# Statistics by quarters, K tiles side by side, and y added by DMA in a fused attention and feed-forward kernel

### What is the reference?

```python
def _ln(x): ...   # (x - mean) / sqrt(var + 1e-5) over H = 4096
x = L0_attn_x                                   # (4, 2048, 4096) f32
qkv = _ln(x) @ Wqkv + bqkv                      # q, k, v of 1024 columns, one head
attn = softmax(q @ k.T / 32) @ v
x = x + _ln(attn @ Wo + bo)                     # called y here
t = _ln(x)
h = relu(t @ up_w) ** 2                         # 8192 wide
routed = ((t @ fc1_w) @ expert_w * sum(top_k(t @ gate_w, 2))) @ fc2_w
x = x + _ln(layernorm(h @ down_w + routed, gamma, beta))
```

### What does the change do?

The first statistics wait for the ones alone; the other constants are waited for later. Those of block 3 follow its quarters as they land. Its first four K tiles run side by side in four banks, each subtracted eighth of x being used for all four. Block 0 is loaded ahead of the weight tile that waits for a free slot; its sums and squares, and block 1's squares, are placed sooner, and block 0's statistics matmuls ahead of V. In the last stage y goes to the output at once, and seven of the eight rows are added to it by accumulating DMAs of the GpSimd queue instead of by VectorE; row 7 is added by VectorE. Row buffers go from three to four.

```diff
-            load_x(3, p).then_inc(x_ld[3], 16)
+            load_x(3, p).then_inc(x3_ld[p], 16)
         load_w1(4)
-        load_w1(5)
         for p in range(4):
             load_x(0, p).then_inc(x_ld[0], 16)
-        for n in range(6, 10):
+        for n in range(5, 10):
...
+        g.wait_ge(y_st[0], 64)
+        g.wait_ge(y_st[1], 64)
+        for i in range(7):
+            for u in range(2):
+                f = slice(2048 * u, 2048 * u + 2048)
+                g.wait_ge(w_rdy, 2 * i + u + 1)
+                g.dma_start(out_d[i, :, f], pt[i % 4][:, f], accum_op=ALU.add).then_inc(o_st[i % 4], 16)
...
             if bi > 0:
                 t.wait_ge(st_var, bi)
+            if bi > 1:
                 t.wait_ge(x_ld[b], 64)
             for p in range(4):
-                if bi == 0:
-                    t.wait_ge(x2_ld[p], 16)
+                if bi < 2:
+                    t.wait_ge((x2_ld if bi == 0 else x3_ld)[p], 16)
...
-        t.wait_ge(s_cst, 64)
+        t.wait_ge(s_one, 16)
         stats(0, 2)
         for dc in range(4):
             t.wait_ge(w1_ld[dc], 16)
             kq_group(o_koth(dc, 2), w1[dc], xc[2], 0 if dc == 0 else None)
         stats(1, 3)
-        for dc in range(4):
-            kq_group(o_koth(dc, 3), w1[dc], xc[3], 1 if dc == 0 else None)
+        banks = [bank_of(o_koth(dc, 3)) for dc in range(4)]
+        for p in range(8):
+            t.wait_ge(xc_rdy, 8 + p + 1)
+            for dc in range(4):
+                for c in range(4 * p, 4 * p + 4):
+                    mm = t.matmul(psp[:, banks[dc]], w1[dc][:, 128 * c:128 * c + 128], xc[3][:, c],
+                                  start=(c == 0), stop=(c == 31))
+                if p == 7:
+                    mm.then_inc(qkv_mm, 1)
+        t.wait_ge(s_cst, 48)
         for dc in range(4, 8):
             t.wait_ge(w1_ld[dc % 5], 16 * (dc // 5 + 1))
             kq_group(o_koth(dc, 2), w1[dc % 5], xc[2])
             kq_group(o_koth(dc, 3), w1[dc % 5], xc[3])
         r_columns((2, 3), 2)
         t.wait_ge(s_onf, 16)
+        own_stats(2)
         for j in range(4):
             n0, n1 = 8 + 2 * j, 9 + 2 * j
             t.wait_ge(w1_ld[n0 % 5], 16 * (n0 // 5 + 1))
             for b in (2, 3):
                 for tc in range(4):
                     v_group(o_voth(j, b, tc), w1[n0 % 5], w1[n1 % 5], xc[b], tc)
-                if j == 0 and b == 3:
...
-                    own_stats(2)
-                if j == 3 and b == 2:
+                if j == 2 and b == 2:
                     own_stats(3)
...
-            if dc == 6:
-                own_sums(0, 1)
-            if dc == 7:
-                own_squares(0, range(4, 8))
+            if dc < 6:
+                own_sums(0, dc - 4)
+            else:
+                own_squares(0, range(8 * dc - 44, 8 * dc - 40))
             kq_evict(o_koth(dc, 3), Ko[:, dc, 512:1024], 3)
             if dc == 5:
-                own_sums(0, 0)
+                own_squares(0, range(0, 4))
             if dc == 6:
-                own_squares(0, range(0, 4))
+                own_squares(0, range(8, 12))
         v.wait_ge(rc_mm, 1)
         v.tensor_copy(rcol[:, 0:8], psp[:, 2, 0:8]).then_inc(rc_cp, 1)
-        own_squares(0, range(8, 16))
...
         def z_row(i):
+            def times_gamma(u):
+                f = slice(2048 * u, 2048 * u + 2048)
+                return v.scalar_tensor_tensor(pt[i % 4][:, f], pt[i % 4][:, f], e(i, 2), gam[:, f],
+                                              ALU.subtract, ALU.mult)
+
             v.wait_ge(vv_ev, 8 * i + 8)
             v.reduce_sum(e(i, 0), sv1[:, i], axis=AX.X)
+            v.drain()
+            v.tensor_scalar_mul(e(i, 2), e(i, 0), 1.0 / H)
+            v.drain()
+            v.tensor_mul(e(i, 3), e(i, 2), e(i, 2))
             v.wait_ge(v_sq, 4 * i + 4)
             v.reduce_sum(e(i, 1), sv2[:, i], axis=AX.X)
-            v.drain()
-            v.tensor_scalar_mul(e(i, 2), e(i, 0), 1.0 / H)
-            v.drain()
-            v.tensor_mul(e(i, 3), e(i, 2), e(i, 2))
             v.drain()
             v.scalar_tensor_tensor(e(i, 4), e(i, 1), 1.0 / H, e(i, 3),
                                    ALU.mult, ALU.subtract).then_inc(v_var, 1)
             if i == 0:
                 v.wait_ge(g_ld, 16)
                 v.wait_ge(b_ld, 16)
+            times_gamma(0).then_inc(z_gam, 1)
+            times_gamma(1).then_inc(z_gam, 1)
...
+                v.wait_ge(z_gam, 2 * i + u + 1)
+                v.scalar_tensor_tensor(pt[i % 4][:, f], pt[i % 4][:, f], e(i, 6), bet[:, f],
                                        ALU.mult, ALU.add, accum_out=zs1[:, i, u:u + 1]).then_inc(z_rdy, 1)
...
         def z_stats(i):
             v.wait_ge(z_rdy, 2 * i + 2)
             v.reduce_sum(e(i, 7), zs1[:, i], axis=AX.X)
+            v.drain()
+            v.tensor_scalar_mul(e(i, 9), e(i, 7), 1.0 / H)
+            v.drain()
+            v.tensor_mul(e(i, 10), e(i, 9), e(i, 9))
             v.wait_ge(z_sq, 2 * i + 2)
             v.reduce_sum(e(i, 8), zs2[:, i], axis=AX.X)
             v.drain()
-            v.tensor_scalar_mul(e(i, 9), e(i, 7), 1.0 / H)
-            v.drain()
-            v.tensor_mul(e(i, 10), e(i, 9), e(i, 9))
-            v.drain()
             v.scalar_tensor_tensor(e(i, 11), e(i, 8), 1.0 / H, e(i, 10),
                                    ALU.mult, ALU.subtract).then_inc(z_var, 1)
...
+        def z_coef(i):
             v.wait_ge(z_sd, i + 1)
             v.reciprocal(e(i, 13), e(i, 12))
...
-                v_evict(i, range(4, 6))
+                v_evict(i, range(4, 5))
             if i > 0:
-                add_y(i - 1)
+                z_coef(i - 1)
             if i < 8:
-                v_evict(i, range(6, 8))
+                v_evict(i, range(5, 8))
+        v.wait_ge(yb_ld, 16)
+        for u in range(2):
+            f = slice(2048 * u, 2048 * u + 2048)
+            v.wait_ge(w_rdy, 14 + u + 1)
+            v.tensor_add(pt[3][:, f], pt[3][:, f], pt[0][:, f]).then_inc(o_add, 1)
...
-                    if j == 1 and b == 2 and tc == 0:
+                    if j == 0 and b == 2 and tc == 0:
                         own_sd(0)
-                    if j == 2:
-                        own_square(1, 8 * (b - 2) + 2 * tc)
-                        own_square(1, 8 * (b - 2) + 2 * tc + 1)
+                    if j == 1 and b == 3 or j == 2 and b == 2:
+                        own_square(1, 8 * (j - 1) + 2 * tc)
+                        own_square(1, 8 * (j - 1) + 2 * tc + 1)
...
-            y.dma_start(y_d[i], xs[i % 2][:]).then_inc(y_st[i % 2], 16)
+            y.dma_start(out_d[i], xs[i % 2][:]).then_inc(y_st[i % 2], 16)
...
+        load_pt(2)
         for tc in range(8):
             y.wait_ge(pb_st[tc], 128)
-        load_y(0)
-        load_pt(2)
-        for i in range(8):
-            for u in range(2):
-                f = slice(2048 * u, 2048 * u + 2048)
-                y.wait_ge(o_add, 2 * i + u + 1)
-                y.dma_start(out_d[i, :, f], pt[i % 3][:, f]).then_inc(o_st[i % 3], 16)
-            if i < 7:
-                load_y(i + 1)
-            if i < 5:
-                y.wait_ge(o_st[i % 3], 32 * (i // 3 + 1))
-                load_pt(i + 3)
-        for s in range(3):
-            y.wait_ge(o_st[s], 32 * (3 if s < 2 else 2))
+        load_pt(3)
+        for i in range(4):
+            y.wait_ge(o_st[i], 32)
+            load_pt(i + 4)
+        y.wait_ge(o_st[0], 64)
+        y.wait_ge(y_st[1], 64)
+        y.dma_start(pt[0][:], out_d[7]).then_inc(yb_ld, 16)
+        for u in range(2):
+            f = slice(2048 * u, 2048 * u + 2048)
+            y.wait_ge(o_add, u + 1)
+            y.wait_ge(yb_ld, 16)
+            y.dma_start(out_d[7, :, f], pt[3][:, f]).then_inc(o_st7, 16)
```

More of the change, by code:

```diff
@@ L119, in build_program @@
     out_d = nc.dram_tensor("out", [8, 128, H], F32, kind="ExternalOutput")
-    y_d = nc.dram_tensor("y_d", [8, 128, H], F32, kind="Internal")
     pa_d = nc.dram_tensor("pa_d", [8, 128, H], F32, kind="Internal")
@@ L161, in build_program @@
     wc = [at(f"wc{k}", [128, H], BF16, (8 * k if k < 8 else 144 + 8 * (k - 8)) * KB) for k in range(10)]
-    pt = [at(f"pt{s}", [128, H], F32, o * KB) for s, o in enumerate((80, 96, 64))]
+    pt = [at(f"pt{s}", [128, H], F32, o * KB) for s, o in enumerate((80, 96, 64, 160))]
     gam = at("gam", [128, H], F32, 176 * KB)
     bet = at("bet", [128, H], F32, 192 * KB)
-    yb = at("yb", [128, H], F32, 160 * KB)
     junk2 = [at(f"junk2_{k}", [128, 2048], BF16, (112 + 8 * k) * KB) for k in range(2)]
@@ L222, in build_program @@
     x2_ld = [sem(f"x2_ld{p}") for p in range(4)]
+    x3_ld = [sem(f"x3_ld{p}") for p in range(4)]
+    s_one = sem("s_one")
     w1_ld = [sem(f"w1_ld{s}") for s in range(5)]
@@ L243, in build_program @@
     pb_st = [sem(f"pb_st{s}") for s in range(8)]
-    pt_ld = [sem(f"pt_ld{s}") for s in range(3)]
+    pt_ld = [sem(f"pt_ld{s}") for s in range(4)]
     g_ld, b_ld, yb_ld = sem("g_ld"), sem("b_ld"), sem("yb_ld")
```

(73 more changed lines are left out.)

### Where does the old version spend its time?

How to read it: one execution, slowest core, us unless ns; L and a number is a source line. 1 busy time by engine, 2 the same in 40 slices (tenths; PEclk the granted TensorE clock), 3 DMA queues, 4 the chain that set the end, 5 groups by cost and what they waited for, 6 DMA issues and landing times.

```text
span 3418.0 us, 37844 instructions; the slowest of 8 cores (3400.3 to 3418.0 us)
## 1 busy us (share of the span) xinstructions
PE 3220.0 (94%) x16184; PEld 1557.6 (46%) x16184; DVE 661.0 (19%) x1049; ACT 483.0 (14%) x703; POOL 124.5 (4%) x239
## 2 busy tenths in 40 slices
PE   6889999999889999999999999999999999989974
PEld 2367446844444444444444444444444444434431
DVE  3378100043610011000000000000000000111387
ACT  2123100124630000000000000000100000000155
POOL 0000000000000000000000000000000000000000
PEclk9999999999999999999999999999999999999997
DMA  9583663514673334433435544455544445997674
GB/s 159 88 132 56 102 103 62 79 17 158 222 148 62 74 74 79 81 75 74 74 74 103 105 100 99 99 101 105 127 74 74 76 79 104 194 202 199 207 282 197
DMA packets 69718, 386.51 MB, mean 113 GB/s; under 512 B 8112, under 2 KB 8496, under 8 KB 34096
## 3 DMA queue, kind: packets, MB, share of 16 engines
q0 software_dynamic: 33840, 243.35, 41.4%
q1 hardware_dynamic: 35712, 140.73, 12.0%
HBM read 560.28 MB, written 67.11 MB: 184 GB/s over the span
## 4 chain that ended last, share of the span: by engine, by line
PE 81%; DMA 7%; DVE 4%; ACT 3%; issue 3%; DVEq 1%; SPq 0%; ACTq 0%; POOLq 0%
PE psp L564 36%; PE psp L640 23%; PE psp L386 9%; PE psp L395 6%; DMA pb_d<-stb 5%; PE psp L686 3%; PE psp L513 2%; PE psp L492 2%; DVE xc L705 1%; DVE xs L861 1%; ACT ob L1094 1%; DMA bet<-bet_d 1%; DVEq L725 1%; DVE pt L952 1%; DMA cs<-cst 1%
## 5 line engine op out<-in xcount | busy, mean ns | idle before, releaser
L564 PE MATMUL psp<-hid,wf 128*128 128x512 bf16 x5120 | 1110.9, 380 | 6.6 <-DMA wf<-Wf 5.5
L640 PE MATMUL psp<-wf,hb 128*128 128x512 bf16 x3456 | 757.4, 382 | 27.9 <-DVE stb L914 26.3
L564 PEld LDWEIGHTS psp<-hid,wf 128*128 128x128 bf16 x5120 | 501.8, 98 | 613.8 <-issue 13.6
L640 PEld LDWEIGHTS psp<-wf,hb 128*128 128x128 bf16 x3456 | 339.7, 98 | 444.3 <-issue 43.6
L905 DVE TENSOR_TENSOR hb<-rl 128x512 bf16<-128x512 bf16 x128 | 54.5, 426 | 1494.9 <-ACT rl L1121 1494.9
L386 PE MATMUL psp<-xc,w 128*128 128x512 bf16 x1024 | 231.9, 388 | 16.3 <-DVE xc L705 16.3
L640 PE MATMUL psp<-wf,moe 128*128 128x512 bf16 x1024 | 222.3, 379 | 1.6 <-DVE hb L905 1.6
L1121 ACT ACTIVATE rl<-psp 128x512 bf16<-128x512 f32 x128 | 76.4, 597 | 918.4 <-PE psp L564 918.4
L686 PE MATMUL psp<-wc,hb 128*128 128x512 bf16 x640 | 149.3, 398 | 27.0 <-DVE pt L925 27.0
L386 PEld LDWEIGHTS psp<-xc,w 128*128 128x128 bf16 x1024 | 100.4, 99 | 147.5 <-issue 33.4
L640 PEld LDWEIGHTS psp<-wf,moe 128*128 128x128 bf16 x1024 | 100.1, 98 | 122.7 <-issue 2.1
(11 more groups left out here) (142 smaller groups left out, 1499.7 us busy)
## 6 DMA issues: line engine op xcount, KB each, us to landing
wf<-Wup POOLq DMA_DIRECT2D x64, 1024.0 KB, 8.4
wf<-Wf POOLq DMA_DIRECT2D x32, 1024.0 KB, 8.8
wf<-WdA POOLq DMA_DIRECT2D x32, 1024.0 KB, 9.1
xc<-xb POOLq DMA_DIRECT2D x16, 1024.0 KB, 33.6
xs<-xn SPq DMA_DIRECT2D x8, 2048.0 KB, 9.7
y_d<-xs SPq DMA_DIRECT2D x8, 2048.0 KB, 7.7
pa_d<-sta SPq DMA_DIRECT2D x64, 256.0 KB, 8.2
stb<-pa_d SPq DMA_DIRECT2D x64, 256.0 KB, 5.9
```

The source lines that it names most:

```text
L564: mm = t.matmul(psp[:, f % 4], w[:, 128 * c:128 * c + 128], x[:, c] if nk == 32 else x[:, c, 512 * h:512 * h + 512], start=(c == 0), stop= ...
L640: mm = t.matmul(psp[:, tc], src[:, c, 128 * tc:128 * tc + 128], w[:, 512 * k:512 * k + 512], start=(is_start and k == 0), stop=(is_stop an ...
```

### How long did it take before?

| what | value |
|---|---|
| median of 3 runs (lowest to highest) | 3428.92 us (3421.43 to 3429.48) |
| profiled execution: time, span of its slowest core | 3419.53 us, 3418.0 us |
| TensorE, VectorE, ScalarE busy in the span | 94%, 19%, 14% |
| TensorE busy in 40 to 60, 100 to 120, 200 to 230, 290 to 320 us | 11.08 of 20, 12.03 of 20, 19.97 of 30, 23.12 of 30 us |
| granted clock in the same stretches | 0.77, 0.74, 0.91, 0.83 |
| last stage, from 3214 us: TensorE (L686) busy, idle before it | 149.3 us, 27.0 us, all behind VectorE's L925 |
| last stage: VectorE's addition of y (L979) | 16 instructions of 2288 ns |
| DMA bytes moved in 20 to 80 us, in 100 to 120 us | 168 to 171 GB/s, 0 |

### What did the forecast say?

With TensorE busy 94% of the span, time could be won only in the opening (7 + 6 + 14 - 7, about 20 us) and the last 200 us (4 us over the rows): 3404 us predicted, range 3386 to 3419.

### What happened to the run time?

Run time went down by 0.6%.

The changed kernel took 3399.43 to 3406.43 us where the kernel before took 3418.77 to 3429.48 us: a ratio of 0.994, with a 95% interval from 0.9918 to 0.9963. Of 3428.5 us that is 20.6 us less, between 12.7 and 28.1 us. These are the times of the three of nine executions of the changed kernel, and of the six of eight of the kernel before, that no long stretch at a lower granted clock drew out; the profiled execution of the changed kernel is not among them (0.80 on cores 0, 1, 6 and 7 up to the first Q tile, a span of 3505.1 us), so each stage is read from a core that ran it undisturbed, and the core is named.

What follows compares the result with a forecast made beforehand.

Steps and rivals of the forecast that it cites:

- The first statistics, released by the ones alone, end 7 us sooner: Opening: statistics no longer wait for a constant landing at 20.9 us but follow x's quarters, ending about 7 us sooner.
- Four K tiles side by side are worth 9 us, less 3 us for the half clock: Block 3's first K tiles: 16 matmuls follow each subtraction, TensorE sets the pace; about 9 us, less some 3 us.
- Sums placed sooner remove 14 us of waiting in V, and new waits cost 7: V groups: most of 14.1 us waiting for ScalarE's evictions goes; new stalls, 6 to 9 us and another, counted as 7.
- The removed addition is worth little, since a row's loop runs through ScalarE: Last stage: looks like 4.5 us a row, but ScalarE's scalings and squares leave only about 0.5 us to win.
- The order of the small operations: Last stage, row statistics: taking the mean ahead of the wait for the squares wins 0.4 us.
- the four squares: Last stage, ScalarE: a row's four squares take some 4.7 us, behind two scalings of some 4.2 us.
- Accumulating DMAs cost nothing while 1 MB takes less than 12 us: Last stage: if 1 MB takes 20 us instead, the fourteen accumulating DMAs set the end, near 3500 us; slower, chance 0.06.
- The sum of the opening: Up to the first Q tile: 7 + 6 + 14 - 7, about 20 us won.
- that of the last stage: Rows of the last stage: 0.5 us from the addition and 0.4 us from the earlier mean, 4 us over the rows.

### Why was the prediction right?

The time fell by 20.6 us (12.7 to 28.1) where about 24 were forecast, and the main cause is the opening: with the opening's edits alone in the kernel before the time fell to 0.9948 of it, 17.8 us of 3422.4, and the first Q tile started 17.4 us sooner. The new last stage alone shortened its rows by 8.6 us in the trace, though the removed additions had taken VectorE 32 us; its whole time, 0.9993 of before (8.6 us less to 3.8 us more), does not resolve that. The steps of the forecast, one by one:

- *The first statistics, released by the ones alone, end 7 us sooner.* Little more than half of that. With the opening's edits alone the first K matmul moved from 46.24 to 42.62 us on core 5, 3.6 us (4.4 us as the median of the cores). The release came as forecast, but the last quarter of x was in use only at 32.8 us, and its sums ended 6.6 us later, at 39.5 us. The lead was then kept (106.68 to 102.89 us at the next block).
- *Four K tiles side by side are worth 9 us, less 3 us for the half clock.* About right. From block 3's first K matmul to the end of K were 92.4 us before and 85.3 us with the opening alone, 7.1 us on core 5 (7.9 us as the median of the cores); with the tiles put back in turn the whole change needed 92.3 and 94.0 us. The 128 matmuls took some 30 us, where at the later pace of 0.2165 us (55.42 us for 256) they would have taken 27.7 us: the granted clock of the changed kernel was 0.83 from 100 to 120 us and 1.00 from 120 to 140 us on that core.
- *Sums placed sooner remove 14 us of waiting in V, and new waits cost 7.* The removed waits were right, 15.3 us on core 5, the ScalarE part of it 12.5 us. The new ones were mis-sized: the forecast saw one of 6 to 9 us ahead of V and another near the second own statistics, but put down 7 us for both, and they came to 6.3 and 6.2 us, 12.5 together. From the end of K to Q only 4.0 us were won on that core (138.4 to 134.4 us; 4.9 us as the median of the cores); with the old placement put back into the whole change it was 138.3 and 138.9 us again.
- *The removed addition is worth little, since a row's loop runs through ScalarE.* Right in mechanism, and tested: moving two of the four squares to VectorE, which gave VectorE more work, shortened the row from 22.76 to 20.75 us. VectorE's wait for the squares rose from 8.9 to 41.0 us, so the 32 us came back as waiting. The size was off: 4 us forecast over the rows, 8.6 us measured, 1.23 us for each of seven steps. The order of the small operations gave 0.43 us of it (0.4 forecast), all the other edits of the last stage 0.80 us (0.5 forecast for the removed addition). The term that was mis-sized is the four squares: put at 4.7 us, they take 4.17 us back to back, since the read of each sum overlaps the next square; so the chain had been held up by VectorE's late evictions by more than was thought, by 1.08 us in the row that the forecast was read from and 0.81 us in the row ahead of it.
- *Accumulating DMAs cost nothing while 1 MB takes less than 12 us.* It took 10.4 us (8.4 to 12.3), and no row waited for its buffer: the only wait for a reload is the first row's.

The sum of the opening was 20 us, and 17.4 us were measured; that of the last stage was 4 us, and 8.6 us were measured. The two misses partly cancel, and that the runs came within a few us of the 3404 us forecast is in part luck. The stages together, 26 us, lie within the interval of the measured 20.6 us; how much of it is given back between them was not settled. In each of the three runs behind that number the slowest core was one with a mean granted clock of 0.971 to 0.973. With two of a row's squares moved to VectorE as well, every core of every run had 0.978 or more, and the whole gain, 41.4 us, matches the stages' 40.1 us. So the clock may have taken the missing 5 us; no run tests it.

### What carries over to other kernels?

Before work is taken off a busy engine, follow the loop once round: where another engine's work begins at the same event and ends later, the freed time turns into a wait for that engine, and the work should be shared between the two instead. Where a producer on another engine paces a consumer tile by tile, let several independent tiles use each piece as it comes, if the banks are free. And when sums are moved sooner, count the new wait at their consumer once for each place that needs them.

### What did the runs show of the hardware that was not expected?

Accumulating in DRAM from the GpSimd queue took twice a plain store of the same size from the other queue. The DMA issues of the last stage (bytes each, median us from issue to landing), changed kernel and kernel before:

```profile
out<-pt POOLq DMA_DIRECT2D x14, 1024.0 KB, 10.4
```

```profile
out<-pt SPq DMA_DIRECT2D x16, 1024.0 KB, 5.0
```

The Trainium skill, "Collectives: The Full Stack", section "The bandwidth ceiling: the fold count and why AG ≠ RS ≠ AR", says of the collectives' adding step that it runs at half the rate of a copy because it reads two sources for each write. The ratio here, 10.4 to 5.0, agrees with that; but the queues differ too, and no run here parts the two. The two plain stores that the changed kernel still makes, at its very end, took 4.1 us.

ScalarE's four squares of a row, each with a sum, follow each other every 1.04 us, the time of one, though each has a read of its sum of 0.19 us behind it: the reads overlap the next square, and only the last one stands ahead of VectorE.
